# Moving first-half additions, band loads and filler matmuls in a GroupNorm and depthwise convolution kernel

**Profile.** The page is one execution under the profiler, slowest core; times in us unless marked ns, Lnnn a source line. Parts: engine busy times, 40 slices in busy tenths (PEclk is TensorE's granted clock), DMA queues, the critical chain, the costliest instruction groups (busy, mean ns, idle before and its releaser), DMA issues.

```text
span 188.3 us, 5073 instructions; the slowest of 8 cores (185.0 to 188.3 us)
## 1 busy us (share of the span) xinstructions
PE 166.0 (88%) x1940; PEld 156.6 (83%) x1940; DVE 153.1 (81%) x268; ACT 144.4 (77%) x183; POOL 146.5 (78%) x203
## 2 busy tenths in 40 slices
PE   0096979879993999999999999999999999999990
PEld 0042769769983999999999899999998999999990
DVE  5887755898998979999988999999988566575761
ACT  6830288799973479898997898989969989999620
POOL 7999838967653759998696899996968999965440
PEclk9999999999998599999999999999999999999997
DMA  5999999999999999999999998999817338080484
GB/s 124 236 311 329 275 248 331 332 291 315 311 317 297 245 315 313 271 254 287 291 295 137 334 280 167 365 376 366 274 36 310 84 97 308 12 338 8 176 322 187
DMA packets 16779, 47.85 MB, mean 254 GB/s; under 512 B 2462, under 2 KB 3915, under 8 KB 16756
## 3 DMA queue, kind: packets, MB, share of 16 engines
q1 hardware_dynamic: 15348, 44.14, 73.3%
q0 software_dynamic: 1152, 2.77, 9.1%
q10 hardware_dynamic: 256, 0.63, 0.9%
HBM read 28.05 MB, written 19.47 MB: 252 GB/s over the span
## 4 chain that ended last, share of the span: by engine, by line
PE 65%; DVE 14%; DMA 6%; POOL 5%; issue 4%; SPq 3%; ACT 1%; POOLq 0%; ACTq 0%; DVEq 0%
PE cps L1000 26%; PE tps L967 19%; PE cps L1011 13%; DMA xin<-in_x_dram 6%; DVE xL L849 5%; DVE bns L795 5%; SPq L393 3%; DVE xin L857 2%; PE tps L1038 2%; POOL z L536 2%; PE cps L1030 1%; PE tps L964 1%; POOL xin L519 1%; PE cps L1004 1%; POOL zf L544 1%
## 5 line engine op out<-in xcount | busy, mean ns | idle before, releaser
L1000 PE MATMUL cps<-band,xT 122*128 122x168 f16 (+1 forms) x864 | 77.5, 235 | 1.9 <-DVE xin L857 0.9
L669 ACT ACTIVATE xT<-tps 120x1280 f16<-120x1280 f32 x47 | 58.1, 1235 | 13.6 <-PE tps L964 13.6
L595 POOL TENSOR_TENSOR xin<-xin,y 128x490 f32<-128x490 f32 x47 | 53.3, 1135 | 17.4 <-DVE xin L857 17.3
L1000 PEld LDWEIGHTS cps<-band,xT 122*128 122x128 f16 x864 | 63.6, 98 | 3.0 <-DVE xin L857 1.6
L849 DVE TENSOR_TENSOR xL<-tps,xT 120x1152 f16<-120x1152 f32 x47 | 63.4, 1349 | 1.8 <-ACT xT L669 1.8
L967 PE MATMUL tps<-ident,z 128*120 128x128 f32 x432 | 56.0, 276 | 2.0 <-ACT z L661 1.3
L967 PEld LDWEIGHTS tps<-ident,z 128*120 128x120 f32 x432 | 47.9, 140 | 2.7 <-issue 2.7
L661 ACT ACTIVATE z<-xin,norm 128x720 f32<-128x720 f32 x48 | 47.6, 993 | 2.6 <-DVE norm L843 2.5
L1011 PE MATMUL cps<-band,xL 122*128 122x168 f16 (+1 forms) x432 | 46.5, 234 | 0.0
L857 DVE SCALAR_TENSOR_TENSOR xin<-cps,chan,xin 128x378 f32<-128x378 f32 (+1 forms) x49 | 29.8, 608 | 18.2 <-PE cps L1011 17.7
L795 DVE BATCH_NORM_STATS2 bns<-xin 128x6 f32<-128x448 f32 x63 | 36.1, 611 | 0.0
(11 more groups left out here) (89 smaller groups left out, 98.5 us busy)
## 6 DMA issues: line engine op xcount, KB each, us to landing
out_dram<-xin SPq DMA_DIRECT2D x47, 392.0 KB, 12.1
xin<-in_x_dram SPq DMA_DIRECT2D x18, 560.0 KB, 17.3
xin<-in_x_dram SPq DMA_DIRECT2D x18, 476.0 KB, 17.6
xin<-in_x_dram SPq DMA_DIRECT2D x12, 392.0 KB, 9.1
band<-taps_strip POOLq DMA_DIRECT2D x24, 112.5 KB, 7.7
rband<-rest_strip SPq DMA_DIRECT2D x12, 105.0 KB
out_dram<-xin ACTq DMA_DIRECT2D x1, 392.0 KB, 3.1
band<-bias_strip SPq DMA_DIRECT2D x12, 5.2 KB
```

The source lines that it names most:

```text
L595: nc.gpsimd.tensor_tensor(xs, xs, y[:, i % 2, :].rearrange("p (r w) -> p r w", w=WIDTHS[1]), ALU.add).then_inc(sum_done, 1)
L669: nc.scalar.activation(xT[0:KP, i % 3, :], tps[0:KP, i % 2, 0:(NT + 1) * P], ACT.Copy).then_inc(hi_ready, 1)
L1000: nc.tensor.matmul(dst[:, :, col:col + cols], xT[0:KB, i % 3, t * P:(t + 1) * P], mats[part][:, :, off:off + cols], start=(t, part) == (sp ...
```

**Starting point.**

- time, median of 2 runs: 190.11 us (189.47 to 190.75)
- profiled execution: 190.41 us, span of its slowest core 188.3 us
- spans of the 8 cores: 185.0 to 188.3 us
- busy share, PE / DVE / ACT / POOL: 88% / 81% / 77% / 78%
- a step of the chain where PE alone holds it: 2.98 us (for instance 66.87 to 69.86 us)
- its matmul L1004 of 112 columns in that chain: 0.05 us at a granted clock of 1.00
- left part on VectorE, L857: 128x378, 608 ns mean
- right part out of `cps` on ScalarE, L684: 128x490, 664 ns mean
- right part added on GpSimd, L595: 128x490, 1135 ns mean

**Computes.**

```python
def reference(x, w77, b77, w53, b53, w35, b35, w7w, w7h, w5w, w5h):   # x: (32, 384, 56, 56) f32
    v = _gn(x)              # GroupNorm: 32 groups of 12 channels, eps 1e-5
    out = dwconv(v, w77, 3, 3) + dwconv(v, w53, 2, 1) + dwconv(v, w35, 1, 2) \
        + dwconv(dwconv(v, w7w, 0, 3), w7h, 3, 0) + dwconv(dwconv(v, w5w, 0, 2), w5h, 2, 0) \
        + (b77 + b53 + b35)[None, :, None, None]
    return x + out          # dwconv: every channel is convolved with its own kernel
```

**Change tried.** The first group is g = 0 ("group one" here), and its steps are i = 0 to 11.

- For channels 2 to 6 of group one the left part is no longer added by VectorE: ScalarE scales it out of `cps` into a new buffer `y0`, and GpSimd adds `y0` to x. TensorE's wait for the free bank follows ScalarE in these steps.
- The 21 statistics pieces ahead of the small matmul are spread anew over steps 0 to 6 of group one: 3, 3, 3, 3, 3, 4, 2 for 3, 3, 1, 3, 4, 5, 2.
- In step 7 of group one 30 dummy matmuls of 120 columns are issued after the convolution and ahead of the small matmul's wait; their result is overwritten.
- The bands' remaining and bias rows of groups two to four are issued by ScalarE's queue, in steps 5 and 9 and in step 1 of the next group, for SyncE's.

```diff
--- before.py
+++ after.py
@@ -78,6 +78,8 @@
 
     AWAKE_FROM, N_AWAKE = 9, (50, 40)
 
+    N_AWAKE_SHARE = 30
+
 
     TRIO = 3
 
@@ -85,10 +87,13 @@
 
 
     N_EARLY = [9, 8, 0, 0]
-    STAT_COUNTS = [[3, 3, 1, 3, 4, 5, 2, 1, 2, 2, 2, 2],
+    STAT_COUNTS = [[3, 3, 3, 3, 3, 4, 2, 1, 2, 2, 2, 2],
                    [2, 2, 2, 2, 2, 1, 1, 1, 2, 2, 2, 1],
                    [2, 2, 2, 2, 2, 2, 1, 0, 0, 0, 0, 0],
                    [0] * CG]
+
+
+    TAKEN = (2, 3, 4, 5, 6)
 
 
     TRIPLE_AT, SCALE_AT = 6, 7
@@ -140,6 +145,7 @@
             rstrip = sb_early("rstrip", [NB, 3, REST, IR, CHUNK, RW], fp16)
             bstrip = sb_early("bstrip", [NB, 2, ROWS, CHUNK, 2, OW], fp16)
         y = sb("y", [P, 2, ROWS * WIDTHS[1]], fp32)
+        y0 = sb("y0", [P, ROWS * WIDTHS[0]], fp32)
         z = sb("z", [P, 2, ZP], fp32)
         xL = sb("xL", [P, 3, NT * P], fp16)
         zf = sb("zf", [P, CHUNK, RP], fp32)
@@ -244,6 +250,8 @@
         half_done = [sem(f"half_done{h}") for h in range(2)]
 
         half_added = sem("half_added")
+        first_taken = sem("first_taken")
+        first_added = sem("first_added")
         y_ready = sem("y_ready")
         sum_done = sem("sum_done")
 
@@ -251,6 +259,21 @@
 
             if value > 0:
                 eng.wait_ge(semaphore, value)
+
+        def added(n):
+
+            return n - taken(n)
+
+        def taken(n):
+
+            return sum(i < n for i in TAKEN)
+
+        def wait_first_half_free(eng, n):
+
+            if n - 1 in TAKEN:
+                eng.wait_ge(first_taken, taken(n))
+            else:
+                wait(eng, half_added, added(n))
 
         def last_group(g):
             return g == GROUPS - 1
@@ -413,11 +436,6 @@
 
             def steps(g):
                 for k in range(NCH):
-                    if not last_group(g):
-                        wait(sp, half_done[0], g * CG + (k + 1) * CHUNK)
-                        load_bias(sp, g + 1, k)
-                        load_rest(sp, g + 1, k)
-
                     if last_group(g) and k == NCH - 1:
                         for i in range(k * CHUNK, CG - 1):
                             sp.wait_ge(sum_done, g * CG + i + 1)
@@ -589,7 +607,14 @@
                         for side in range(2):
                             pads(g + 1, 0, side)
                     if n < LAST:
-                        pool.wait_ge(half_added, n + 1)
+                        if n in TAKEN:
+                            pool.wait_ge(first_taken, taken(n + 1))
+                            xs = x_half(g % XRING, i, 0)
+                            nc.gpsimd.tensor_tensor(xs, xs, y0[:, :].rearrange("p (r w) -> p r w", w=WIDTHS[0]),
+                                                    ALU.add).then_inc(first_added, 1)
+                            pool.wait_ge(first_added, taken(n + 1))
+                        else:
+                            pool.wait_ge(half_added, added(n + 1))
                         pool.wait_ge(y_ready, n + 1)
                         xs = x_half(g % XRING, i, 1)
                         nc.gpsimd.tensor_tensor(xs, xs, y[:, i % 2, :].rearrange("p (r w) -> p r w", w=WIDTHS[1]),
@@ -643,6 +668,12 @@
                     nc.scalar.activation(halo_rows(j, side), halo_bank(j, side).rearrange("p (i r) -> p i r", r=HALO),
                                          ACT.Copy).then_inc(halos_taken, 1)
 
+            def load_rest_and_bias(g, k):
+
+                act.wait_ge(half_done[0], (g - 1) * CG + (k + 1) * CHUNK)
+                load_rest(act, g, k)
+                load_bias(act, g, k)
+
             def standard_deviation(g):
 
                 act.wait_ge(var_ready, g + 1)
@@ -675,6 +706,13 @@
                 wait(act, transposed, (chunk - 1) * CHUNK)
                 nc.scalar.activation(zr[:, chunk % 2, :, 0:2 * RP].rearrange("p i (a b) -> p i a b", b=RP),
                                      zf[:, :, :].unsqueeze(2).to_broadcast([P, CHUNK, 2, RP]), ACT.Copy).then_inc(rest_step, 1)
+
+            def take_first_half(i):
+
+                act.wait_ge(half_done[0], i + 1)
+                wait(act, first_added, taken(i))
+                nc.scalar.activation(y0[:, :].rearrange("p (r w) -> p r w", w=WIDTHS[0]), c_half(0), ACT.Identity,
+                                     scale=chan[:, i:i + 1]).then_inc(first_taken, 1)
 
             def take_second_half(g, i):
 
@@ -751,6 +789,8 @@
                     g2, i2, there = later(g, i, 4)
                     if there:
                         normalise(g2, i2)
+                    if g * CG + i in TAKEN:
+                        take_first_half(i)
                     if i == SCALE_AT and not last_group(g):
                         standard_deviation(g + 1)
                     g2, i2, there = later(g, i, 3)
@@ -759,10 +799,14 @@
                     g2, i2, there = later(g, i, 4)
                     if there and i2 % CHUNK == 0:
                         rest_copy(g2, i2 // CHUNK)
+                    if i % CHUNK == 1 and i > CHUNK and not last_group(g):
+                        load_rest_and_bias(g + 1, i // CHUNK - 1)
+                    if i == 1 and g > 0:
+                        load_rest_and_bias(g, NCH - 1)
 
             for g in range(GROUPS):
                 steps(g)
-            act.wait_ge(half_added, LAST + 2)
+            act.wait_ge(half_added, added(LAST) + 2)
             store_channel(act, GROUPS - 1, CG - 1)
 
         @block.vector
@@ -861,7 +905,7 @@
 
                 if g * CG + i == LAST:
                     add_half(g, i, 1)
-                    dve.wait_ge(half_added, LAST + 1)
+                    dve.wait_ge(half_added, added(LAST) + 1)
                 add_half(g, i, 0)
 
             dve.wait_ge(weights_loaded, 16)
@@ -929,7 +973,8 @@
                 for i in range(CG):
                     if i == SCALE_AT and not last_group(g):
                         variance(g + 1)
-                    add_first_half(g, i)
+                    if g * CG + i not in TAKEN:
+                        add_first_half(g, i)
                     g2, i2, there = later(g, i, 2)
                     if there:
                         low(g2, i2)
@@ -987,7 +1032,7 @@
                 pe.wait_ge(hi_ready, n + 1)
                 for h in (1, 0):
                     if h == 0:
-                        wait(pe, half_added, n)
+                        wait_first_half_free(pe, n)
                     else:
                         wait(pe, y_ready, n)
                     dst = c_rows(h)
@@ -1028,6 +1073,12 @@
 
                 for t in range(times):
                     nc.tensor.matmul(cps[:, 1, 0:P], ident16[:, :], ident16[:, :], start=True, stop=True)
+
+            def stay_awake_for_share():
+
+                for t in range(N_AWAKE_SHARE):
+                    nc.tensor.matmul(cps[:, 0, ROWS * PITCHES[0]:BANK], ident16[:, :], ident16[:, 0:BANK - ROWS * PITCHES[0]],
+                                     start=False, stop=True, skip_group_check=True)
 
             def shift_halos(j):
 
@@ -1076,7 +1127,9 @@
                         pe.wait_ge(taps_loaded[i // CHUNK], (g + 1) * N_TAPS * 16)
                     convolve(g, i)
                     if i == SCALE_AT and not last_group(g):
-                        share_triples(g + 1, False)
+                        if g == 0:
+                            stay_awake_for_share()
+                        share_triples(g + 1, g == 0)
                     if there and not ahead:
                         transpose(g2, i2)
 
```

**Estimate beforehand.** VectorE was taken to set the pace in group one's second half, TensorE the chain from there on. Undropped core 185.0 less 1.3 gives about 183.7, slowest perhaps 184.1, plus 2.1 makes 186.2 us, range 184.8 to 188.6.

**After the run.** Change in run time: -0.53%.

The kernel after takes 189.21 us (median of 43 runs), the kernel before 189.87 us (42 runs beside them). The ratio is 0.9947, 95% interval 0.9932 to 0.9962: 0.5% faster. The forecast was 186.2 us.

What follows compares the result with a forecast made beforehand.

Steps and rivals of the forecast that it cites:

- TensorE is nearly always on the chain: From behind group one's idle stretch to the end: what is won there reaches the end, undropped core 185.0 to about 183.7 us.
- The step that held: Group one: five left additions, 2.6 us, leave VectorE; statistics near 57.4 for 60.4 us, small matmul near 59.2, 1.3 earlier.
- the clock's part: Behind group one's idle stretch: if TensorE stays busy and the clock at 1.00, cores that now drop gain 3 us more.
- ScalarE's and the dummies' sums: Group one: ScalarE falls about 1 us behind, step-7 convolution ends near 57.6 us; 30 dummies cost 1.5 us, partly in idle time.
- The band loads change nothing: Band loads of later groups: moving them to ScalarE's queue should change nothing, as they are not on the chain.
- the sum: End of kernel: slowest core perhaps 184.1 us, plus 2.1 us between span and time, gives 186.2 us.

Runs made afterwards that it cites:

- 8 dummies, fewer stores: Kernel after with 8 dummy matmuls of 120 columns in 32 bits for the 30, and only channels 0, 4 and 8 of the first group's output stored: 187.53 us, ratio 0.9845.

**Why the prediction was wrong.**

**The main cause.** The forecast was 186.2 us, and 189.21 us was measured, because what TensorE won was lost again at the last group's x. The forecast said that from group one to the end TensorE is nearly always on the chain, so that what is won reaches the end. That step failed. It was read from a profile in which TensorE was slow enough: the last rows of x landed only 1.2 to 4.5 us ahead of the time at which VectorE took them up, and the DMA engines were busy without a pause until about 130 us. In the kernel after VectorE is ready for them at 122.1 to 122.5 us, and on the slowest core they land at 125.1 us. Six of the eight cores wait for x of this group, VectorE up to 3.4 us in two waits, and TensorE on that core loses 2.7 us of the 4.6 it had won. With three quarters of the first group's output not stored, to relieve the DMA engines, the kernel after took 187.11 us (ratio 0.985 to the kernel before) and had no such wait on any core; the kernel before with the same cut took 189.67 us (0.997). So the change is worth 1.2% with x in time and 0.5% (ratio 0.9947, 0.9932 to 0.9962) as it is. Of the 3.0 us between forecast and result, 2.1 are gone with the fewer bytes (189.2 against 187.1 us; the kernel before gains 0.5 us by the same cut), and most of the rest is the longer end told below.

**Group one was foreseen.** The step that held: VectorE loses five left additions, the statistics come earlier, the dummies keep TensorE busy, the granted clock stays at 1.00 (2.4 GHz) in place of 0.50, and the small matmul starts earlier, at 58.0 to 58.5 us where 59.2 was forecast. By the small matmul of group two core 4 was 4.6 us ahead (95.31 against 99.88 us), where 1.3 and 3, so 4.3 us, were forecast for a core whose clock had fallen. That this fits is in part luck: 0.8 us of it is a later start that core 4 had before, and the clock's part was smaller than forecast (both below).

**ScalarE's and the dummies' sums came out, the prices of their parts not all.** The forecast gave ScalarE about 1 us of delay. Most steps of group one still take 2.99 us; one takes 3.90 (the convolutions of core 4 begin at 47.78 and 51.68 us), in which TensorE waits 0.70 us for remaining rows that come late behind ScalarE's copy of them: 0.9 us. But a piece on ScalarE takes 0.61 us, and was put at 0.45; an addition on VectorE takes 0.60 us, and was put at 0.51. The dummies take 1.58 us from the first to the small matmul, forecast 1.5. On core 0, whose group one began at the same time in both profiles (38.84 and 38.76 us), the small matmul comes 1.55 us earlier, forecast 1.3. Core 4 was 0.8 us late from the start in the profile before (39.61 against 38.81 us), and this is why it shows 2.26 us there.

**"The band loads change nothing" was wrong at the new pace.** They were off the chain only before. With the dummies alone added to the kernel before and the bands left on SyncE's queue, three cores wait 0.2 to 1.6 us for band rows, and the ratio is 1.000 (0.996 to 1.004). With the bands put back on SyncE's queue in the kernel after, the ratio is 0.999 (0.993 to 1.004), in place of 0.995; the intervals overlap, so a gain of the move in time is possible and not proved. The move may also have a price: with the dummies and the move but without the offload, no core waits for these rows, yet five cores wait 0.6 to 2.5 us for x of the last group, where none does with the dummies alone; the ratio is 1.000 (0.995 to 1.005) all the same. The Trainium skill, DMA: Bandwidth & Descriptors, section "Issuing engines are not separate DMA queues", says that issuing on several engines saves only the sequencer's time, usually small beside the transfer. The traces agree on the first half: the last rows of x land at 119.5 to 125.1 us with the move and at 119.2 to 124.0 us in the kernel before, so no earlier. They differ on the second: SyncE's list also holds waits for stores, and TensorE of one core waited 1.6 us for band rows issued behind these.

**The clock was over-valued.** The forecast counted 3 us on the cores whose clock fell. From the small matmul of group one to that of group two the cores whose clock held took 37.1 to 37.2 us before; three others took 37.9 to 38.1 us, and the three on which it fell longest 39.2 to 39.4 us. After, all take 37.1 us. So the fall had cost 2.1 to 2.3 us at most. The 3 us were read from a difference of 3.3 us in span, and that also holds core 4's later start of 0.8 us. What was won on these cores did not reach the time either. The kernel before with the dummies alone holds 1.00 behind the small matmul on all eight cores and has a ratio of 1.000. The kernel after without its dummies holds it too, and has 0.994 (0.990 to 0.998), as with them: beside the offload they were not needed for the clock, and they set the small matmul back by about 1.1 us (57.12 against 58.26 us on cores that stood alike at the first one, 23.32 and 23.30 us). In that kernel the best cores end at 182.2 us and the worst at 187.8. The part that gains is likely the offload, as without it the ratio is 1.000 (0.995 to 1.005) and with it 0.995 (0.993 to 0.996); the intervals overlap, so this is not proved.

**A tail that was not in the sum.** The forecast took the end to stay as far behind the last addition as it was. SyncE's final wait for the stores was 3.3 to 3.5 us on every core before, and is 3.8 to 4.7 us after. It took 0.5 to 1.4 us of the cores' gains: core 0 issues its last store 1.66 us earlier and ends 0.6 us earlier. It comes with the dummies: in the kernel after without them the wait is 3.2 to 3.5 us. With x in time the slowest core ends at 184.9 us where the forecast had 184.1, and this longer wait, 3.8 to 4.5 us there, is enough for the difference.

**What to carry to other kernels.**

Before summing what a faster engine wins, look at the share of the DMA engines: if they are busy without a pause up to some time, whatever is needed from them near that time can be a second bound close behind the first, and it has to be asked of each load when it lands and when it is needed. Here 1.2 to 4.5 us lay between the two before the change, and on some cores the change won more than that. A metric that takes the slowest of eight cores follows the unluckiest of them, so look at all cores: with the offload and no dummies the best core ended at 182.2 us where it had been 185.0, and the slowest at 187.8 where it had been 188.3. Relieving the cores on which x comes last comes before another saving on TensorE; of the ways to do so only fewer bytes was tried here.

**What the hardware showed that was not expected.**

Thirty dummy matmuls in the middle lengthen the end by about 1 us: the final wait is 3.8 to 4.7 us in the kernel after and 3.2 to 3.5 us in the same kernel without them. In each of the profiles of kernels without dummies (before, before with fewer stores, after without dummies) the instruction queue moves 15 blocks of 16 KB; with them it moves 16. The profile's rows of the instruction queue, and of ScalarE's last store (KB, us to landing), before and after:

```profile
q8 instruction: 15, 0.25, 0.5%
...
out_dram<-xin ACTq DMA_DIRECT2D x1, 392.0 KB, 3.1
```

```profile
q8 instruction: 16, 0.26, 0.6%
...
out_dram<-xin ACTq DMA_DIRECT2D x1, 392.0 KB, 3.8
```

The DMA packets of the eight cores, worked out from the traces' packet records:

```
kernel                     last instruction block starts,   the last packet of the last store
                           against the last store's first   ends behind the 17th from the
                           packet (us)                      end by (us)
before                     -11.3 to -10.7                   0.09 to 0.20
after, no dummies          -11.3 to -10.7                   0.09 to 0.17
after                      -3.2 to -2.0                     0.44 to 1.39
before, dummies alone      -3.0 to -1.6                     0.50 to 1.42
8 dummies, fewer stores    -2.1 to -1.9; +3.0, +3.3         0.20 to 0.49; 0.09, 0.15
```

The other four profiles fit: -3.2 to -1.6 us and 0.33 to 1.54 us with dummies, -11.2 to -10.7 us and 0.10 to 0.16 us without. The last block takes 0.9 to 1.9 us as one packet. When it falls just ahead of the last store, all but a few of the store's packets end as before, and the last ones up to 1.4 us later. On the two cores of the last line where it came behind the store instead, that delay is absent. The Trainium skill, DMA: Bandwidth & Descriptors, section "Queues, rings and completion order", says that a DMA engine takes turns between its queues a whole packet at a time. The block does not stand in the last store's own way: in the kernel after its packet has ended 0.9 to 1.6 us before that store's first packet starts. But the store issued just ahead, by SyncE's queue, ends 0.5 to 1.5 us behind that first packet, where it ends 0.06 to 0.17 us behind it without dummies, and the last store's end follows 1.0 us later on each core. So one engine seems to carry the delay from the block through the store ahead to the last one. The records do not say which engine carried the block, and no run moved the block alone, so this explanation is supported and not proved.

The clock's fall came behind a long idle stretch, and not on every core. With TensorE busy 2.13 to 2.58 of 5 us, from 55 to 60 us in the profile before, the granted clock from 60 to 65 us was 0.50 on cores 1, 4 and 7, 0.66 on cores 2, 3 and 5, and 1.00 on cores 0 and 6 of the same execution. With 3.67 to 4.06 of 5 us busy, by the dummies alone, it stayed at 1.00 there on all eight.
